# Layer 0 attention: the product with V in two halves of its columns

**Profile.** How to read it: one execution, slowest core, us unless ns; L and a number is a source line. 1 busy time by engine, 2 the same in 40 slices (tenths; PEclk the granted TensorE clock), 3 DMA queues, 4 the chain that set the end, 5 groups by cost and what they waited for, 6 DMA issues and landing times. The chain is left out here.

```text
span 2756.7 us, 42246 instructions
## 1 busy us (share of the span) xinstructions
PE 2448.6 (89%) x16082; PEld 1256.9 (46%) x16082; DVE 1743.5 (63%) x2574; ACT 1189.1 (43%) x1549; POOL 1644.7 (60%) x711
## 2 busy tenths in 40 slices
PE   8899999999999999867599999999595788888888
PEld 3344444444444444325477777777352222222244
DVE  5777767766677677139554444444366878776567
ACT  1105555555555555624133333333221465665633
POOL 1006999988899989841155665656126277875333
PEclk9999999999999999989799999999797899999999
DMA  6513435334444343553499999999621000000032
GB/s 222 188 55 84 101 81 127 81 87 94 112 109 99 81 96 66 115 159 118 130 251 245 252 241 251 248 246 242 192 98 39 28 9 5 9 5 13 14 111 85
DMA packets 160680, 330.08 MB, mean 120 GB/s; under 512 B 19728, under 2 KB 72592, under 8 KB 151056
## 3 DMA queue, kind: packets, MB, share of 16 engines
q0 software_dynamic: 39696, 145.77, 24.8%
q1 hardware_dynamic: 120832, 182.17, 20.4%
HBM read 180.30 MB, written 79.17 MB: 94 GB/s over the span
## 5 line engine op out<-in xcount | busy, mean ns | idle before, releaser
L677 DVE TENSOR_REDUCE at_top<-at_pair 128x2 f32<-128x1024 f32 x512 | 622.1, 1220 | 270.3 <-PE at_pair L511 270.1
L369 POOL TENSOR_TENSOR at_acc<-at_acc,at_prob 128x2048 f32<-128x2048 f32 x155 | 720.3, 4647 | 100.8 <-DMA at_prob<-at_prob 75.1
L615 ACT ACTIVATE at_prob<-at_pair 128x1024 f32<-128x1024 f32 x512 | 522.9, 1025 | 490.8 <-PE at_pair L533 470.8
L533 PE MATMUL at_pair<-at_q,at_k 64*128 64x512 f32 x2048 | 417.9, 488 | 0.0
L1007 DVE TENSOR_REDUCE at_top<-at_pair 128x2 f32<-128x1024 f32 (+3 forms) x320 | 330.5, 1059 | 110.9 <-PE at_pair L897 57.2
L983 ACT ACTIVATE at_prob<-at_pair 128x1024 f32<-128x1024 f32 (+3 forms) x320 | 280.5, 895 | 218.1 <-PE at_pair L884 118.2
L511 PE MATMUL at_pair<-at_k,at_q 64*128 64x512 f32 x2048 | 342.0, 415 | 12.6 <-issue 9.0
L1541 PE MATMUL ex_ps_g<-ex_xeT,ex_gu 128*128 128x256 f32 x1536 | 343.5, 380 | 0.0
L1511 POOL DMA_INDIRECT mid_x2sum<-ex_y,ex_to x128 | 206.4, 1613 | 209.1 <-issue 167.5
L1541 PEld LDWEIGHTS ex_ps_g<-ex_xeT,ex_gu 128*128 128x128 f32 x1536 | 288.1, 191 | 36.8
L547 PE MATMUL at_ps_v<-at_prob,v 128*32 128x512 f32 x2048 | 274.3, 608 | 2.5 <-ACT at_both L621 2.5
(11 more groups left out here) (238 smaller groups left out, 3189.3 us busy)
## 6 DMA issues: line engine op xcount, KB each, us to landing
at_prob<-at_prob POOLq DMA_DIRECT2D x65, 1024.0 KB, 7.4
ex_gu<-in_gate_up SPq DMA_DIRECT2D x64, 768.0 KB, 6.3
mid_qk<-at_k SPq DMA_DIRECT2D x64, 256.0 KB
ex_dn<-in_down SPq DMA_DIRECT2D x64, 256.0 KB, 4.4
at_k<-mid_qk SPq DMA_DIRECT2D x8, 1024.0 KB, 8.1
at_q<-mid_qk SPq DMA_DIRECT2D x32, 256.0 KB, 6.3
at_q<-mid_qk SPq DMA_DIRECT2D x128, 64.0 KB, 5.6
mid_ctx<-at_ctx SPq DMA_DIRECT2D x32, 256.0 KB, 2.3
```

What stands on the lines that cost most here:

```text
L369: pool.tensor_tensor(acc[u % 2][:], acc[u % 2][:], prob[s % NP][:], ALU.add).then_inc(pool_done, 1)
L533: mm = pe.matmul(to[:, r, :], k[g % 2][p][at, kt * P:(kt + 1) * P], q[u % 3][p][o][at, :], start=False, stop=(o == 1))
L615: act.activation(prob[s % NP][:, 2 * p:2 * p + 2, :], bank("score", 2 * s + p)[:], ACT.Exp, scale=D ** -0.5).then_inc(exp_done, 1)
L677: dve.reduce_max(top[u % 2][:, 2 * p:2 * p + 2, j, part], bank("top", n)[:], AX).then_inc(top_done, 1)
```

**Starting point.**

| what | value |
|---|---|
| median of 3 runs | 2762.95 us |
| the profiled execution, its own time | 2758.39 us |
| its span in the trace | 2756.7 us |
| TensorE busy, whole span | 2448.6 us (89%) |
| 450 to 950 us: TensorE busy | 486.0 of 500 us |
| 450 to 950 us: VectorE, ScalarE, GpSimd busy | 350.2, 278.1, 447.9 us |
| granted TensorE clock, 450 to 950 us | 1.00 |

**Reference program.**

```python
q = q * cos + rotate_half(q) * sin
k = k * cos + rotate_half(k) * sin
scores = jnp.einsum('bhqd,bhkd->bhqk', q, k) * scale
probs = jax.nn.softmax(scores, axis=-1)
ctx = jnp.einsum('bhqk,bhkd->bhqd', probs, v)
```

**Patch.**

`values` is given a range of columns. In each step, the first half of the columns (of the step two before) runs right behind the first scores, and the second half behind the second scores, each ahead of the maximum products that follow. Only the first half waits for the exponentials; only the second half signals. ScalarE's copy of a unit's finished `ps_v` moves from ahead of the second exponential of its step to behind it. The last two steps keep the whole product.

```diff
+    FRONT, BACK = slice(0, QC // 2), slice(QC // 2, QC)
...
-                def values(s):
+                def values(s, columns=slice(0, QC)):
...
-                    pe.wait_ge(exp_done, 2 * s + 2)
-                    if s == 0:
-                        pe.wait_ge(v_done, NT)
-                    elif s == first:
-                        pe.wait_ge(raw_ready, u)
+                    if columns.start == 0:
+                        pe.wait_ge(exp_done, 2 * s + 2)
+                        if s == 0:
+                            pe.wait_ge(v_done, NT)
+                        elif s == first:
+                            pe.wait_ge(raw_ready, u)
                     for h in range(GROUP):
                         d = (g * GROUP + h) * D
-                        mm = pe.matmul(ps_v[h * D:(h + 1) * D, :], v_sb[:, kt, d:d + D], prob[s % NP][:, h, :],
-                                       start=(s == first), stop=(s == last), skip_group_check=True)
-                    if not plan.pe_sums(s):
+                        mm = pe.matmul(ps_v[h * D:(h + 1) * D, columns], v_sb[:, kt, d:d + D], prob[s % NP][:, h, columns],
+                                       start=(s == first and columns.start == 0), stop=(s == last), skip_group_check=True)
+                    if columns.stop == QC and not plan.pe_sums(s):
                         mm.then_inc(pv_done, 1)
...
                 for s in range(NS):
                     scores(s, 0)
+                    if s >= LAG:
+                        values(s - LAG, FRONT)
                     for n in plan.tops_after[s, 0]:
                         top_product(n)
+                    scores(s, 1)
                     if s >= LAG:
-                        values(s - LAG)
-                    scores(s, 1)
+                        values(s - LAG, BACK)
                     for n in plan.tops_after[s, 1]:
                         top_product(n)
...
                     exponents(s, 0)
+                    exponents(s, 1)
                     for u in range(NU - 1):
                         if s == plan.span[u][1] + LAG:
                             take_values(u)
-                    exponents(s, 1)
```

**Estimate beforehand.** TensorE was taken to set the pace of layer 0's attention, at 3.64 us a step. Adding 0.3 us against 0.21 removed gave 0.09 us on some 240 steps, about +20 us: 2778 us, range 2742 to 2806.

**Outcome.** The kernel now needs 2.4% more time.

The changed kernel takes 2828.56 us (median of 4 runs, 2826.61 to 2832.37), against 2762.49 us for the kernel before in the same series: 66 us more, a ratio of 1.0237, 95% interval 1.0224 to 1.025. The direction was forecast, the size was not: the forecast was 2778 us, with a range that ended at 2806.

The account below looks back on a forecast made before the run.

Parts of the forecast that it names:

- The direction: Whole kernel: slower, forecast 2778 us; chance 0.57 of slower by over 0.2%, 0.29 of faster by over 0.2%.
- the wait for the exponential vanishes: Layer 0's attention, maximum product's weight load: its 0.40 us idle wait would vanish, saving about 0.25 us a step, 0.21 over all.
- half a product with V costs more than half: Layer 0's attention on TensorE: a half takes 0.64 us against 1.06 whole, so two halves cost about 0.2 us more.
- The step that failed is the sum of what is added: Each step of layer 0's attention: 0.2 us for two halves plus 0.1 for entering the second group, 0.3 us added.
- entering the second group adds about 0.1 us: TensorE, scores to second half product with V: scores run 0.74 us ahead of V, 0.65 ahead of a maximum product.
- The terms that the forecast counted: Per step on TensorE: about 0.2 us for halves and 0.1 for entering added, 0.21 removed with the wait.

**Why the prediction was wrong.**

The main cause: the change put each half of the product with V between the scores and the maximum product. With the halves moved behind the maximum products, and the split kept, the kernel took 2770.07 us against 2764.02 before (ratio 1.0026) instead of 2828.56 against 2762.49 (1.0237). So the place, and not the split, makes some 58 of the 66 us. It does so only with the maximum product's float weights: with that product made of bf16 products on constants, which leaves the maxima out, and a tenth of the exponent's scale, the kernel took 2766.65 us with the halves ahead of the maximum products and 2764.27 with them behind. Both of these are shown. The mechanism is read from the traces: between scores and maximum product lay the one boundary between groups at which TensorE loaded the next weights under the products before, and V broke it.

- **That the wait for the exponential vanishes** held. The weight load of the maximum product used to wait until ScalarE had read the scores in its bank. This idle time fell from 82.9 us to 0.4 in the whole kernel. By starts it was worth some 0.23 us in a steady step (3.64 us, against some 3.41 for the same pieces without it); the forecast had 0.25, or 0.21 over all steps. (Its 0.65 us for scores leaves out their first two products; by whole starts they take 0.69. Layer 0's exponentials start from 210 to 1175 us, not from 230 to 1200. Neither changes its sum.)
- **That half a product with V costs more than half** held, at a smaller size: a half takes 0.57 us from start to start and the whole 1.00, so two halves cost 0.14 us more, where the forecast had 0.2 from busy times. Kept together, sixteen short products with their loads took as long as eight long ones: with V ahead of the first maximum product the kernel took 2822.11 us in two halves and 2819.62 whole.
- **The step that failed is the sum of what is added**, 0.3 us, with "entering the second group adds about 0.1 us". It counted the way into V, which measured 0.09 (scores ahead of V take 0.78 us, ahead of a maximum product 0.69), and put the way out, into the maximum product, at nothing. Before the change a maximum product always stood behind scores; where no wait held it up it took 0.46 us with scores behind it and 0.56 with V behind it. Right behind V it takes 0.58 though scores follow: 0.11 us more, twice a step. So 0.14, 0.09 and 0.22 are added, 0.45 in all, against 0.23 removed. That is 0.22 us a step (3.86 against 3.64), where the forecast had 0.09 net; on the 234 steps that have halves and maximum products it is 51 us.
- **That the direction came out right is luck in good part.** The terms that the forecast counted, at the sizes that were measured, cancel: 0.14 and 0.09 added, 0.23 removed. The kernel with the halves behind the maximum products shows just this: its step is about 3.65 us, as before, the idle time for the exponential fell from 82.9 to 21.6 us, and it took 6 us more in all, about as much as its gaps at the unit changes grew (17.6 us against 11.6). What made the changed kernel slower is the term that was put at nothing.
- **Why the way out differs by what follows.** Behind V the next group's weight load does not run ahead of its product: the load path idles 0.41 us behind a half and the load starts with the product, for scores as for maximum products. For scores that load is bf16, 0.093 us each; for the maximum product it is float, 0.185 each. Further, a bf16 load behind float products of the same 64-row shape was not ahead either (0.27 us idle), so the boundary from maximum product to scores was open already, and V in it costs little beyond its way in. From float scores to the float maximum product the load did run ahead, by 0.23 us; that is the boundary the change broke. The idle load path by itself is not the price: with the bf16 maximum product it idles 0.41 us behind V just the same, and the step with the halves ahead was even the shorter, 3.57 against 3.61 us. In that kernel the scores' load also ran ahead behind the maximum product, by 0.22 us. That the type decides is shown; how much is the length of the load and how much its start cannot be told apart by these runs.
- The Trainium skill, "TensorE: Matmul & The Clock Gate", Part 3 on packing small matmuls, says that a weight load overlaps running products only where the two use different rows of the array. The trace agrees behind V, whose products use all rows: 0.41 us of idle load path behind each half. It differs where float scores stood ahead of the float maximum product: its first two loads, one for each 64-row half, ran 0.23 us ahead while products ran on the same two halves. It differs inside V too: with both halves together, loads of V ran from 0.24 us behind its first product on, while its products ran on all rows. There the measurement decides.
- **What the prediction did not look at: the unit changes.** The whole product with V had stood between the last maximum product and the scores that wait until VectorE has negated the next unit's maxima and so freed a bank. Its going raised TensorE's gap there from 0.83 to 1.82 us, 14 times, 25.5 us instead of 11.6. In the profile nine of these gaps were followed by a stretch at 1.2 GHz, which cost 1.44 to 1.51 us each, some 13 us (in one of them a half step took 3.37 us instead of 1.91). With V whole and in its old place in the steps at the unit changes alone the kernel took 2809.59 us, 19 us less, and not 27, as part of a wait came back (scores behind the transposed maxima 1.18 us instead of 0.78); the granted clock from 300 to 1180 us was 1.00 again instead of 0.98. How often the clock falls behind such a gap varies: with the same fourteen gaps of 1.82 us there are one, two and five such stretches in the kernels with V whole ahead of the first maximum product, with both halves together there, and with the halves ahead and the bf16 maximum product. So the 13 us are this profile's and no fixed price.
- **The account.** 51 us of longer steps, 14 of longer gaps and 13 at the lower clock make 78. From this go the waits that the change did take away: TensorE's piece at the transposed maxima fell from 0.72 to 0.21 us, 14 times, 7 us, and 2.8 us of idle TensorE ahead of maximum products. That leaves about 68, against 66 measured. The kernel with the halves behind the maximum products takes back most of all three: its gaps are 17.6 us together, and its granted clock from 300 to 1100 us is 1.00.

Putting V whole ahead of the maximum product was expected to gain and lost about 2% (2819.62 us): the two maximum products of a step came close together, VectorE took their maxima in one run of 2.39 us, and the next scores waited for a bank. Moving the copy of the finished product on ScalarE was not tried alone; the kernel with the halves behind keeps it and is 6 us above the kernel before.

**What to carry to other kernels.**

Before a group of products is put between two others, look at the weight load of what will follow it: where the next load starts ahead of its product in the trace, the boundary is hidden, and breaking it can cost more than the group's own way in, as it did here with float weights; where the load path already idles, a group can go in for little more than its way in, here 0.09 us. Then ask what the moved piece was covering at rare points, such as the end of a unit: a product that fills a wait there is worth its own length and perhaps a stretch at the full clock. Price a moved piece by start-to-start times in both of its neighbourhoods, way in and way out.

**What was not expected of the hardware.**

A gap of 1.82 us on TensorE was followed by a fall to 1.2 GHz in nine of fourteen cases in the changed kernel, and in one, two and five of fourteen in three others with the same gaps. Gaps of 1.25 us (halves behind the maximum products, with float and with bf16) and of 0.83 us were followed by one in none of fourteen in any kernel that had them. So the length of the gap alone does not settle whether the clock falls. Weight loads of float and of bf16 with the same 64 by 128 shape took 0.185 and 0.093 us. And sixteen products of 256 columns with sixteen loads ran in the time of eight of 512 with eight loads, 1.00 us, as long as they stood together.
